# A new order of calls on PE, ACT, DVE and POOL in a two-layer attention and feed-forward kernel

**Profile.** The page is one execution under the profiler, slowest core; times in us unless marked ns, Lnnn a source line. Parts: engine busy times, 40 slices in busy tenths (PEclk is TensorE's granted clock), DMA queues, the critical chain, the costliest instruction groups (busy, mean ns, idle before and its releaser), DMA issues. The chain is left out here.

```text
span 76.0 us, 2536 instructions; the slowest of 8 cores (75.4 to 76.0 us)
## 1 busy us (share of the span) xinstructions
PE 67.4 (89%) x946; PEld 52.6 (69%) x946; DVE 61.0 (80%) x200; ACT 54.0 (71%) x146; POOL 41.5 (55%) x92
## 2 busy tenths in 40 slices
PE   3996999998996998889998988999998999999930
PEld 3874736856494783574864627987997999999720
DVE  3847979979998829895998899585877996999970
ACT  1603798999999989769585598599997756865300
POOL 7550899902305572967938876033887499742200
PEclk9999999999999999999999999999999999999999
DMA  0997049920000000000000000000000000020002
GB/s 1 196 206 251 23 71 344 347 104 0 9 4 4 0 0 13 0 0 0 9 0 0 9 0 0 0 9 0 0 0 0 13 0 0 0 69 4 0 0 69
DMA packets 1900, 3.33 MB, mean 44 GB/s; under 512 B 472, under 2 KB 1376, under 8 KB 1760
## 3 DMA queue, kind: packets, MB, share of 16 engines
q1 hardware_dynamic: 1600, 2.98, 13.3%
q10 hardware_dynamic: 288, 0.20, 1.1%
HBM read 2.91 MB, written 0.26 MB: 42 GB/s over the span
## 5 line engine op out<-in xcount | busy, mean ns | idle before, releaser
L451 DVE TENSOR_REDUCE neg_max<-score_bank 128x8 f32<-128x512 f32 x16 | 10.7, 684 | 1.9 <-PE score_bank L443 1.8
L778 POOL TENSOR_SCALAR up_one<-up_one 128x256 f32<-128x256 f32 x16 | 6.6, 412 | 9.2 <-ACT up_one L758 4.3
L459 DVE TENSOR_TENSOR shifted<-score_bank,neg_max 128x512 f32<-128x512 f32 x16 | 10.8, 683 | 0.2
L473 ACT ACTIVATE probs_t<-score_bank 128x512 f32<-128x512 f32 x16 | 9.4, 602 | 1.0 <-PE score_bank L465 0.6
L465 PE MATMUL score_bank<-early_sb,shifted 128*128 128x128 f32 x64 | 9.4, 275 | 0.0
L465 PEld LDWEIGHTS score_bank<-early_sb,shifted 128*128 128x128 f32 x64 | 7.3, 141 | 1.7 <-DVE shifted L459 0.8
L787 DVE SCALAR_TENSOR_TENSOR act_e<-silu,up_one 128x256 f32<-128x256 f32 x16 | 7.2, 463 | 1.2 <-ACT silu L772 0.7
L820 DVE SCALAR_TENSOR_TENSOR early_sb<-score_bank,w_tok,early_sb 128x128 f32<-128x128 f32 x22 | 6.7, 344 | 1.0 <-PE score_bank L803 0.6
L803 PE MATMUL score_bank<-w_down,act_e 128*128 128x128 f32 x44 | 6.9, 279 | 0.3 <-DVE act_e L787 0.3
L188 ACT ACTIVATE xn<-early_sb,attend_shift_by,attend_rstd 128x128 f32<-128x128 f32 x8 | 4.0, 498 | 4.1 <-POOL attend_shift_by L184 4.1
L489 PEld LDWEIGHTS o_bank<-v_bd,probs_t 128*32 128x32 f32 x512 | 5.1, 110 | 1.9 <-ACT probs_t L473 1.2
(11 more groups left out here) (174 smaller groups left out, 196.5 us busy)
## 6 DMA issues: line engine op xcount, KB each, us to landing
w_gate_up<-in_gate_up SPq DMA_DIRECT2D x1, 1024.0 KB, 7.5
w_down<-in_down SPq DMA_DIRECT2D x1, 512.0 KB, 6.0
w_sq<-in_squares SPq DMA_DIRECT2D x1, 448.0 KB, 4.3
early_sb<-in_early SPq DMA_DIRECT2D x1, 256.0 KB, 5.5
out<-early_sb SPq DMA_DIRECT2D x2, 128.0 KB, 1.7
keys_sb<-in_keys_in SPq DMA_DIRECT2D x1, 192.0 KB, 5.2
keys_sb<-in_keys_in SPq DMA_DIRECT2D x1, 142.5 KB, 2.9
early_sb<-in_early ACTq DMA_DIRECT2D x1, 128.0 KB, 5.4
```

The lines of the kernel that those rows point to most:

```text
L451: dve.tensor_reduce(neg_max[:, i, s * HALF:(s + 1) * HALF], by_score(score_banks[i % 2][s][:]), AX.X, ALU.max, negate=True).then_inc(max_d ...
L459: dve.tensor_tensor(by_score(shifted[i % 2][:, s]), by_score(score_banks[i % 2][s][:]), neg_max[:, i, s * HALF:(s + 1) * HALF].unsqueeze(2 ...
L473: act.activation(probs_t[i % 2][:, s * PAIRS:(s + 1) * PAIRS, :], score_banks[i % 2][s][:].rearrange("p (n t) -> p n t", t=P), ACT.Exp, sc ...
L778: pool.tensor_scalar(up_one[k][:], up_one[k][:], LIMIT + 1.0, 1.0 - LIMIT, ALU.min, ALU.max).then_inc(clipped, 1)
```

**Timings so far.**

| | us |
|---|---|
| time, median of 3 runs | 78.05 (77.94 to 78.20) |
| the profiled execution's own time | 77.78 |
| its span on the slowest core | 76.0 |
| PE busy | 67.4 (89%) |
| DVE busy | 61.0 (80%) |
| ACT busy | 54.0 (71%) |
| POOL busy | 41.5 (55%) |

**Computes.**

```python
x = x + xattn(layernorm(x), ctx, ctx, Wq, Wk, Wv)                  # layer 0, no output product
x = x + ffn0(layernorm(x), W_r, W_k, W_v, mu_r, mu_k)
x = x + xattn(layernorm(x), ctx, ctx, Wq, bq, Wk, bk, Wv, bv, Wo, bo)  # layer 1
x = x + moe(layernorm(x), router, gate_up, down)                   # 8 experts, top 2

# xattn: per head softmax(q k^T / sqrt(8)) v
# ffn0:  x_prev = x shifted by one token
#        sigmoid((mu_r x + (1-mu_r) x_prev) W_r^T) * (relu((mu_k x + (1-mu_k) x_prev) W_k^T)^2 W_v^T)
# moe:   gate = min(g, 7); up = clip(u, -7, 7); act = (up + 1) * gate * sigmoid(1.702 gate)
#        out = sum over experts of w[t, e] * (act W_down[e] + b_down[e])
```

**Change tried.** The lists of calls of PE, ACT, DVE and POOL are reordered. No call is added, removed or altered; only the order within each engine's list differs. The number of moved lines is large; these are the parts of the diff around the start, the end of layer 0 and the start of the mixture of experts.

```diff
 # PE
                 warm_up(pe, 4)
                 project_keys(pe, 0)
-                hold_clock(pe, 1)
-                hold_clock(pe, 1)
                 project_keys(pe, 1)
                 turn_tokens(pe, 0)
+                hold_clock(pe, 1)
                 hold_clock(pe, 1)
                 hold_clock(pe, 1)
                 project_queries(pe, 0)
                 project_values(pe, 0)
                 scores(pe, 0)
                 hold_clock(pe, 1)
+                project_keys(pe, 2)
                 turn_tokens(pe, 1)
-                project_keys(pe, 2)
+                hold_clock(pe, 1)
+                hold_clock(pe, 1)
                 project_queries(pe, 1)
-                hold_clock(pe, 1)
                 turn_shifted(pe, 0, 0)
...
                 mix_values(pe, 1)
+                turn_mix(pe, 0)
                 scores(pe, 3)
-                turn_mix(pe, 0)
+                project_mix(pe, 0)
                 turn_shifted(pe, 2, 0)
+                mix_kv(pe, 0)
                 turn_shifted(pe, 2, 1)
-                project_mix(pe, 0)
-                mix_kv(pe, 0)
                 turn_shifted(pe, 3, 0)
+                turn_mix(pe, 1)
                 mix_values(pe, 2)
-                turn_mix(pe, 1)
                 turn_shifted(pe, 3, 1)
                 project_mix(pe, 1)
+                turn_tokens(pe, 4)
                 mix_values(pe, 3)
-                turn_tokens(pe, 4)
+                project_queries(pe, 4)
                 mix_kv(pe, 1)
-                project_queries(pe, 4)
...
                 scores(pe, 7)
+                turn_shifted(pe, 6, 1)
                 turn_moe(pe, 0)
-                turn_shifted(pe, 6, 1)
+                mix_values(pe, 6)
                 turn_moe(pe, 1)
                 turn_shifted(pe, 7, 0)
-                mix_values(pe, 6)
-                gate_up_unit(pe, 0)
+                turn_shifted(pe, 7, 1)
                 route(pe, 0)
                 turn_attention(pe, 2)
-                turn_shifted(pe, 7, 1)
-                gate_up_unit(pe, 1)
                 mix_values(pe, 7)
                 project_out(pe, 2)
+                gate_up_unit(pe, 0)
+                gate_up_unit(pe, 1)
+                turn_attention(pe, 3)
                 gate_up_unit(pe, 2)
-                turn_attention(pe, 3)
 # ACT
                 copy_queries(act, 0)
+                place_values(act, 0)
                 apply_run(act, 1)
-                place_values(act, 0)
+                apply_run(act, 2)
                 copy_tokens(act, 1)
-                apply_run(act, 2)
+                build_second_keys(act, 0)
                 copy_queries(act, 1)
-                build_second_keys(act, 0)
...
                 exponentiate(act, 1, 1)
-                build_second_keys(act, 3)
                 copy_queries(act, 3)
+                apply_mix(act, 0)
                 build_second_keys(act, 4)
-                apply_mix(act, 0)
+                copy_mix(act, 0)
                 build_second_keys(act, 5)
-                copy_mix(act, 0)
-                exponentiate(act, 2, 0)
                 build_second_keys(act, 6)
                 activate_mix(act, 0)
                 square_mix(act, 0)
+                build_second_keys(act, 7)
+                exponentiate(act, 2, 0)
...
                 exponentiate(act, 7, 0)
-                drain_unit(act, 0)
+                exponentiate(act, 7, 1)
                 copy_attention(act, 2)
-                exponentiate(act, 7, 1)
                 raise_first(act)
                 load_silu(act)
+                drain_unit(act, 0)
                 drain_unit(act, 1)
 # DVE
                 measure_run(dve, 2)
-                measure_run(dve, 3)
+                set_more_constants(dve)
                 build_more_keys(dve)
                 find_max(dve, 0, 0)
+                find_max(dve, 0, 1)
                 shift(dve, 0, 0)
-                find_max(dve, 0, 1)
                 shift(dve, 0, 1)
                 scale_mix_weights(dve)
+                measure_run(dve, 3)
...
                 shift(dve, 3, 0)
-                shift(dve, 3, 1)
                 finish_mix(dve, 0)
                 measure_run(dve, 4)
+                shift(dve, 3, 1)
```

More of the change, by code:

```diff
@@ L871, in _ @@
                 scores(pe, 1)
+                project_queries(pe, 2)
                 turn_shifted(pe, 0, 1)
-                project_queries(pe, 2)
                 project_values(pe, 1)
@@ L876, in _ @@
                 scores(pe, 2)
+                turn_tokens(pe, 3)
                 turn_shifted(pe, 1, 0)
-                turn_tokens(pe, 3)
                 turn_shifted(pe, 1, 1)
@@ L903, in _ @@
                 turn_shifted(pe, 4, 0)
+                turn_mix(pe, 3)
+                scores(pe, 5)
                 turn_shifted(pe, 4, 1)
-                scores(pe, 5)
-                turn_mix(pe, 3)
+                project_mix(pe, 3)
                 mix_values(pe, 4)
-                project_mix(pe, 3)
                 turn_tokens(pe, 6)
-                turn_attention(pe, 0)
                 turn_shifted(pe, 5, 0)
@@ L913, in _ @@
                 project_queries(pe, 6)
+                turn_shifted(pe, 5, 1)
+                turn_attention(pe, 0)
+                scores(pe, 6)
                 project_out(pe, 0)
-                turn_shifted(pe, 5, 1)
-                scores(pe, 6)
                 mix_values(pe, 5)
@@ L920, in _ @@
                 project_queries(pe, 7)
+                turn_shifted(pe, 6, 0)
                 project_out(pe, 1)
-                turn_shifted(pe, 6, 0)
                 scores(pe, 7)
+                turn_shifted(pe, 6, 1)
                 turn_moe(pe, 0)
-                turn_shifted(pe, 6, 1)
+                mix_values(pe, 6)
                 turn_moe(pe, 1)
                 turn_shifted(pe, 7, 0)
-                mix_values(pe, 6)
-                gate_up_unit(pe, 0)
+                turn_shifted(pe, 7, 1)
                 route(pe, 0)
                 turn_attention(pe, 2)
-                turn_shifted(pe, 7, 1)
-                gate_up_unit(pe, 1)
                 mix_values(pe, 7)
                 project_out(pe, 2)
+                gate_up_unit(pe, 0)
+                gate_up_unit(pe, 1)
+                turn_attention(pe, 3)
                 gate_up_unit(pe, 2)
-                turn_attention(pe, 3)
                 turn_weights(pe, 0)
@@ L944, in _ @@
                 down_unit(pe, 1)
+                turn_moe(pe, 2)
                 down_unit(pe, 2)
                 gate_up_unit(pe, 6)
-                turn_moe(pe, 2)
+                turn_moe(pe, 3)
                 down_unit(pe, 3)
-                down_unit(pe, 4)
-                turn_moe(pe, 3)
                 gate_up_unit(pe, 7)
                 route(pe, 1)
+                sum_biases(pe, 0)
+                down_unit(pe, 4)
                 down_unit(pe, 5)
                 gate_up_unit(pe, 8)
+                gate_up_unit(pe, 9)
                 down_unit(pe, 6)
-                gate_up_unit(pe, 9)
-                sum_biases(pe, 0)
                 gate_up_unit(pe, 10)
+                gate_up_unit(pe, 11)
                 down_unit(pe, 7)
-                gate_up_unit(pe, 11)
                 gate_up_unit(pe, 12)
@@ L966, in _ @@
                 down_unit(pe, 10)
+                turn_weights(pe, 1)
                 down_unit(pe, 11)
@@ L969, in _ @@
                 down_unit(pe, 12)
-                turn_weights(pe, 1)
                 down_unit(pe, 13)
+                down_unit(pe, 14)
                 sum_biases(pe, 1)
-                down_unit(pe, 14)
                 down_unit(pe, 15)
@@ L993, in _ @@
                 exponentiate(act, 0, 0)
-                exponentiate(act, 0, 1)
                 build_second_keys(act, 2)
                 copy_queries(act, 2)
+                exponentiate(act, 0, 1)
                 apply_run(act, 3)
                 place_values(act, 1)
+                build_second_keys(act, 3)
+                copy_tokens(act, 3)
                 exponentiate(act, 1, 0)
-                copy_tokens(act, 3)
                 exponentiate(act, 1, 1)
-                build_second_keys(act, 3)
                 copy_queries(act, 3)
+                apply_mix(act, 0)
                 build_second_keys(act, 4)
-                apply_mix(act, 0)
+                copy_mix(act, 0)
                 build_second_keys(act, 5)
-                copy_mix(act, 0)
-                exponentiate(act, 2, 0)
                 build_second_keys(act, 6)
@@ L1011, in _ @@
                 square_mix(act, 0)
+                build_second_keys(act, 7)
+                exponentiate(act, 2, 0)
+                apply_mix(act, 1)
                 exponentiate(act, 2, 1)
-                build_second_keys(act, 7)
-                apply_mix(act, 1)
+                split_hi(act, 0)
+                copy_mix(act, 1)
                 exponentiate(act, 3, 0)
-                copy_mix(act, 1)
-                split_hi(act, 0)
```

(120 more changed lines are left out.)

**Outcome.** Run time went down by 0.58%.

| | before | after |
|---|---|---|
| time, median of 20 runs | 78.02 us (77.79 to 78.29) | 77.57 us (77.31 to 83.9) |
| ratio, 95% interval | | 0.9942 [0.9928, 0.9956] |
| span of the profiled execution, by core | 75.4 to 76.0 us | 75.0 to 76.2 us |

The change makes the kernel 0.45 us faster (0.58%). The ratio is of undisturbed runs: five of the 20 runs of after, at 79.02 to 83.9 us, are not in it, and none of the 20 of before is left out.

The account below looks back on a forecast made before the run. No single engine was taken to bound the kernel before about 49 us, and PE from there on. Gains of 1.1 us less costs of 0.5 us took 0.6 us off 78.05 us: 77.45 us, range 76.2 to 78.8 us.

Parts of the forecast that it names:

- The bound: Whole kernel: no single engine bounds it before about 49 us, PE does after; only idle time before then can be won.
- The chain of layer 0's feed-forward: PE's 0.73 us wait for k_act of tile 0: copy_mix(0) and project_mix(0) come forward, 0.4 us gain.
- The chain into scores(4): DVE stood idle 1.31 us at 28.10 us; reordered DVE and PE calls can shorten the chain, 0.3 us gain.
- The fill of PE's wait around 45 us: PE's 0.48 us wait for xm: mix_values(6) and route, moved ahead, fill it, 0.4 us gain.
- The cost of this move: ACT drains unit 0 after the 1.28 us silu table load, so unit 2 on PE may wait: 0.1 us cost.
- The start: Start of the kernel: a moved clock-holding product and a moved measure_run(3) cost 0.2 us each.
- clock-holding product: One of six on PE, moved from the wait for the context to right ahead of project_queries(0): about 0.2 us cost.
- measure_run(3) moved into a stretch where DVE is busy: It leaves DVE's slack at 8 us; 0.2 us cost after what the later wait absorbs.
- the rival with place_values(0) ahead of apply_run(1): Delayed scores(1) plus drains behind the table load cost 1.2 us, ending at 78.7 us; slower by over 0.3%: chance 0.31.

**Why the time came near the forecast, and by another way.**

The forecast was 77.45 us and the measured time 77.57 us. The number came near by luck, for the account of it was wrong: every gain was expected ahead of 49 us and none behind, and the traces show the reverse.

**What made the kernel faster.** POOL's factor of tile 2 now stands ahead of the clips, and PE's down_unit(4) stands behind other work that was ready; both lie in the stretch from 43 us on. The first is shown by putting it back; the second is read from the traces and was not isolated. With the old lists up to 43 us and the new ones behind, the kernel was 0.69% faster than before (0.9931 [0.9905, 0.9957]), as much as the whole change (0.9942 [0.9928, 0.9956]). In all traces with both parts, the stretch from the first product of the experts' second layer to the end takes 19.95 us, against 20.38 us before.

The first part is a handover. The "factor" is the norm's factor that POOL computes ahead of a tile's transposition, and the "clips" are POOL's part of each expert unit. In the kernel before, POOL (core 7) waited 2.16 us with clip_unit(1) for ACT and took the factor of tile 2 after it:

```profile
52.37 0.40 POOL L778 TENSOR_SCALAR up_one<-up_one 128x256 f32<-128x256 f32 x1 [2.16 <-ACT up_one L766]
52.85 0.45 POOL L179 TENSOR_TENSOR moe_var_eps<-moe_moments,eps 128x1 f32<-128x1 f32 x1
...
55.41 0.25 POOL L179 TENSOR_TENSOR moe_var_eps<-moe_moments,eps 128x1 f32<-128x1 f32 x1
```

In the kernel after, project_out(2) stands ahead of the first gate and up units on PE, and add_projected(2) and measure_moe(2) stand ahead of normalise(7) on DVE. They come 1.4 us earlier there (medians over the cores; on core 7 measure_moe(2) starts at 51.60 us before and at 49.82 us after):

```profile
51.60 0.29 DVE L173 BATCH_NORM_STATS2 moe_stats<-early_sb 128x6 f32<-128x128 f32 x1
```

```profile
49.82 0.29 DVE L173 BATCH_NORM_STATS2 moe_stats<-early_sb 128x6 f32<-128x128 f32 x1
```

So POOL takes the factor at 50.41 us, in time that it would only have waited. By 54.23 us it is at the factor of tile 3:

```profile
50.41 0.19 POOL L179 TENSOR_TENSOR moe_var_eps<-moe_moments,eps 128x1 f32<-128x1 f32 x1 [2.17 <-DVE moe_moments L175]
...
51.67 0.89 POOL L778 TENSOR_SCALAR up_one<-up_one 128x256 f32<-128x256 f32 x2
...
54.23 0.19 POOL L179 TENSOR_TENSOR moe_var_eps<-moe_moments,eps 128x1 f32<-128x1 f32 x1 [0.42 <-DVE moe_moments L175]
```

With that one call of POOL put back behind the clips, the stretch took 20.31 us again: unit 3's clip came 0.38 us later, act_unit(3) on DVE ended 0.38 us later (0.23 us of it a later start, the rest a longer run beside POOL's work) and down_unit(4) on PE started 0.36 us later. By the times alone that kernel (0.9957 [0.9929, 0.9986]) is not told apart from the change, so this rests on the trace.

The second part is on PE. Before, PE waited 0.30 us for act_e ahead of down_unit(4) (last line of the first block, core 7), and turn_moe(3), unit 7 and the second routing stood behind that wait. Counted by starts, the wait cost some 0.50 us: down_unit(4) started 0.94 us after down_unit(3), where down_unit(2) had started 0.44 us after down_unit(1). After (second block), these and sum_biases(0) go first, down_unit(4) starts at 59.15 us, and PE never waits there.

```profile
55.39 0.60 PE L803 MATMUL score_bank<-w_down,act_e 128*128 128x128 f32 x4
55.83 0.61 PE L803 MATMUL d_bank<-w_down,act_e 128*128 128x128 f32 x4
...
57.10 0.64 PE L803 MATMUL score_bank<-w_down,act_e 128*128 128x128 f32 x4
58.04 0.71 PE L803 MATMUL score_bank<-w_down,act_e 128*128 128x128 f32 x4 [0.30 <-DVE act_e L787]
```

```profile
56.81 0.61 PE L803 MATMUL score_bank<-w_down,act_e 128*128 128x128 f32 x4
...
58.00 0.58 PE L647 MATMUL score_bank<-w_router,xm_t 128*128 128x96 f32 x4
58.52 0.71 PE L722 MATMUL o_bank<-bias_alpha,w_tok_t 8*128 8x128 f32 x4
59.15 0.71 PE L803 MATMUL score_bank<-w_down,act_e 128*128 128x128 f32 x4
```

Neither part pays alone: the new lists only from 53 us on gave 1.000 of before and a stretch of 20.44 us; those only up to 53 us, with the factor early but the lists behind as before, gave 0.9971 [0.9932, 1.0011] and a stretch of 20.31 us. PE's new order without DVE's was 1.76% slower, because DVE stood 1.43 us in gather_unit(4), ahead of act_unit(6). From down_unit(0) to down_unit(13) PE took 16.85 us before and 16.16 us after, 0.69 us less, of which the wait makes up 0.30 us by the idle time and some 0.50 us by the starts; what makes the rest was not isolated. The kernel ends with DVE, and less arrives there: the last gather_unit ends 0.42 us earlier, counted from the span's start.

**The steps of the prediction.**

- The bound: the change "can win only idle time of the chains before about 49 us", as PE is full behind that. This step failed. It took PE at 4.00 of 4 us as work that no order can shorten. But a wait was left at 58.04 us, and PE's time from down_unit(0) to down_unit(13) still fell by 0.69 us.
- The chain of layer 0's feed-forward, 0.4 us credited: PE's wait for k_act ahead of mix_kv(0) fell from 0.73 to 0.29 us and mix_kv(0) came 0.4 us earlier, as forecast. It did not last: PE got a new wait of 0.62 us for xf at 29.22 us, and scores(4) came 0.22 us later than before.
- The chain into scores(4), 0.3 us credited: it did not come. DVE's single wait of 1.31 us became 0.54 and 0.80 us, 1.34 us in all.
- The fill of PE's wait around 45 us with mix_values(6) and the routing, 0.4 us credited: mix_values(6) came 0.97 us earlier and route(0) 0.42 us, and the silu table load 0.84 us. The drain of unit 0, moved behind the load, took that back: the first act_e came only 0.11 us earlier and down_unit(0) no earlier. The cost of this move had been put at 0.1 us; going by these times it was about 0.7 us, though no run put this one call back.
- The start, 0.4 us of costs (0.2 us for a clock-holding product moved ahead of project_queries(0), 0.2 us for measure_run(3) moved into a stretch where DVE is busy): the product costs what was forecast (six rows in 0.83 us where four took 0.61 us, project_queries(0) 0.18 us later, counted from turn_tokens(0)). A second such product also moved, to ahead of project_queries(1), which had no price. scores(1) came 0.48 us later, as the rival with place_values(0) ahead of apply_run(1) had it, and mix_values(0) 0.5 us later; which of the moved calls did it was not isolated. With the old order of the first 16 us put back the time was the same (0.9936 [0.9906, 0.9966] against 0.9942), and the trace up to down_unit(0) was shorter by 0.16 us only, so most of this is no cost in the end: mix_values(1) stood within 0.15 us of the same place either way.

Up to 53 us gains and costs cancel to 0.04 us, where the sum had a gain of 0.6 us. The forecast came near only because a gain of 0.43 us that it had ruled out lay behind that point.

On the table load, the Trainium skill, "ScalarE: Activation LUTs", section "What ACT_TABLE_LOAD costs", states 1283 ns for the load and some 1380 ns of drain with it for a switch. The trace agrees on the load (1.28 us) and shows no drain on either side of it: the activation ahead of it ends at 48.86 us, the load runs from 48.87 us to 50.15 us, and the next activation starts at 50.16 us. The trace decides.

**What to carry to other kernels.**

An engine that is full in the busy table can still lose time to the order of its list: look for calls whose input is late and that hold ready work behind them. Look on the lightly used engines too: POOL was busy 54% of the span, and a norm's factor of 1.5 us behind a waiting clip, where it could have run during the wait, delayed the clips behind it. Here the reorder paid only across engines, so move the consumer's call along with the producer's; PE's list alone cost 1.8%. When a call starts earlier, follow it to the first product that all lists lead to before counting the gain: calls that came 0.4 to 1.4 us earlier ahead of 53 us left down_unit(0) where it was, and the one that paid did so through a list changed behind it.

**What the runs showed of the hardware.**

In the two profiled executions the schedule is rigid once it runs: from mix_values(0) to the end, the eight cores of the kernel before took 58.58 to 58.62 us and those of the kernel after 57.66 to 57.74 us. What differs between cores lies ahead of that: turn_tokens(0) started at 6.31 to 7.18 us before and at 6.21 to 7.42 us after.

DVE and POOL slow each other in one case. Over all cores of both traces, act_unit on DVE (two inputs in SBUF) takes 0.40 to 0.43 us when POOL computes nothing beside it and up to 0.68 us when it does; POOL's clip takes 0.40 us, and up to 0.63 us beside DVE. DVE's shift, whose large input is in PSUM and only a small one in SBUF, takes 0.67 to 0.69 us in both cases. These core 7 lines of after show two act_units in 1.09 us beside POOL's clips and a subtraction, where two at 52.38 us, with POOL idle but for the first 0.18 us, took 0.79 us:

```profile
52.38 0.79 DVE L787 SCALAR_TENSOR_TENSOR act_e<-silu,up_one 128x256 f32<-128x256 f32 x2 [1.03 <-ACT silu L772]
...
55.49 0.88 POOL L778 TENSOR_SCALAR up_one<-up_one 128x256 f32<-128x256 f32 x2
56.16 1.09 DVE L787 SCALAR_TENSOR_TENSOR act_e<-silu,up_one 128x256 f32<-128x256 f32 x2
56.48 0.49 POOL L639 TENSOR_TENSOR xm_lo<-xm_t,xm_hi 128x128 fp32r<-128x128 f32 x1
```

The Trainium skill, "SBUF — State Buffer", section "Who interferes with whom", states that a DVE instruction with two SBUF inputs contends with a GpSimd instruction that reads SBUF, and that one with at most one SBUF input, outside the modes that use two ports, does not. The traces agree, with the times above. So calling POOL's work earlier can also lengthen DVE's, which no list shows.
